# Second attention, second routing and its experts joined into one phase

## What was changed

The two phases become one. The expert programs are called at the end of the attention's programs, and the expert weights and the router's buffers lie in memory that the attention has done with. Projections of batches 0 to 2 stand in the last groups; VectorE copies their rows out of PSUM (ScalarE did), adds the residuals, takes the statistics of the layer norm and normalises batches 0 to 2 (ScalarE did). Factors are taken one group earlier. The router's banks in PSUM differ for layer 1. The core of the diff:

```diff
-NORM_AT = 3
+NORM_AT = 2
+Y_BANK, Z_BANK = (1, 2, 0, 1), (1, 2, 1, 1)
...
+    def early_rows(self, ve, b):
+
+        ve.wait_ge(self.norm.rstd_ready, b + 1)
+        for t in range(b * NI, (b + 1) * NI):
+            last = self.nc.vector.tensor_scalar(self.xn[:, t, :], self.sb["x"][:, t, :], self.norm.mv[:, t, 0:1],
+                                                self.norm.rstd[:, t:t + 1], ALU.subtract, ALU.mult)
+        last.then_inc(self.norm.xn_ready, 1)
...
 # SyncE
-                    if at_step == NORM_AT - 2:
+                    if at_step == NORM_AT - 1:
                         gather_sums(b)
-                    if at_step == NORM_AT - 1:
+                    if at_step == NORM_AT:
                         gather_outputs(b)
...
                 if g == GROUPS - 3:
                     gather_sums(B - 1)
-                if g == GROUPS - 2:
                     gather_outputs(B - 1)
...
             factors_out(B - 1)
             factors_in(B - 1)
+            loaded = sb["experts_in"][1]
+            sp.wait_ge(score_mm, NE * (GROUPS - 4))
+            for dst, name in zip(sb["w_up"][1], ("w1_1", "w3_1")):
+                sp.dma_start(dst[:], dram[name]).then_inc(loaded, 16)
...
+            router.rows_out(sp)
+            experts_sync(sp)
 # GpSimd
             for g in range(GROUPS):
+                if g == GROUPS - 1:
+                    router.norm.deviations(gp, 0)
                 causal(g, 0)
+                if g == GROUPS - 1:
+                    router.norm.deviations(gp, 1)
...
-                    b, n = g // KVH - 1, g % KVH - NORM_AT - 3
+                    b, n = g // KVH - 1, g % KVH - NORM_AT - 2
...
+            router.norm.deviations(gp, 2)
+            router.norm.deviations(gp, 3)
+            experts_gpsimd(gp)
 # VectorE
+            def rows_copied(b):
+                ve.wait_ge(y_mm, b + 1)
+                nc.vector.tensor_copy(y_t(b), PS[:, Y_BANK[b], :].rearrange("p (i d) -> p i d", i=NI)).then_inc(y_ready, 1)
+
             def residual(b):
                 ve.wait_ge(z_mm, b + 1)
                 xb = x_sb[:, b * NI:(b + 1) * NI, :]
-                nc.vector.tensor_tensor(xb, xb, PS[:, 2, :]...
+                nc.vector.tensor_tensor(xb, xb, PS[:, Z_BANK[b], :]...
+                ve.wait_ge(upd_ready, b + 1)
+                router.norm.variances(ch, b)
...
-                if g == GROUPS - 2:
-                    residual(0)
-                    late(1)
-                    factors(B - 1)
-                elif g == GROUPS - 1:
-                    residual(1)
-                    late(2)
-                    last_batch()
-                elif g == GROUPS - 3:
-                    ve.wait_ge(coef_ready, JH)
-                    late(0)
+            ve.wait_ge(coef_ready, JH)
+            factors(B - 1)
+            rows_copied(0)
+            rows_copied(1)
+            late(0)
+            residual(0)
+            rows_copied(2)
+            residual(1)
+            router.early_rows(ve, 0)
+            residual(2)
+            late(1)
+            router.early_rows(ve, 1)
+            last_batch()
+            late(2)
             late(3)
-            residual(2)
+            router.early_rows(ve, 2)
+            router.choose(ve, ch, 0)
             residual(3)
-            ve.wait_ge(upd_ready, B)
+            router.norm.lines(ve, B - 1)
+            router.shared_tail(ve)
+            router.places(ve, ch, 0)
+            router.choose(ve, ch, 1)
+            router.places(ve, ch, 1)
...
+            router.sources(ve, ch)
+            experts_vector(ve)
 # ScalarE
-                if g >= GROUPS - 3 and g < GROUPS - 1:
-                    copy_rows(g - (GROUPS - 3))
             copy_outputs(GROUPS - 1)
-            copy_rows(2)
+            router.modulate(ac, 0)
+            router.modulate(ac, 1)
             ac.wait_ge(late_at_mm, 1)
...
             copy_rows(last)
+            router.modulate(ac, 2)
+            for b in range(B - 1):
+                router.rows_back(ac, b)
+            router.normalise(ac, B - 1)
+            router.modulate(ac, B - 1)
+            router.rows_back(ac, B - 1)
+            router.weights(ac)
+            experts_scalar(ac)
 # TensorE, in the loop
                 rows(2)
+                if g == GROUPS - 2:
+                    second_projection(0)
+                    second_projection(1)
+                if g == GROUPS - 1:
+                    second_projection(2)
                 scores(g, 2)
                 rows(3, 4)
-                if g > GROUPS - 3:
-                    second_projection(g - (GROUPS - 2))
                 scores(g, 3)
                 rows(5)
                 values(g, 0)
                 if g == GROUPS - 3:
                     pe.wait_ge(max_done, NA * GROUPS)
-                if g >= GROUPS - 3 and g < GROUPS - 1:
-                    first_projection(g - (GROUPS - 3))
+                    first_projection(0)
+                    first_projection(1)
+                if g == GROUPS - 2:
+                    first_projection(2)
+                if g == GROUPS - 1:
+                    router.rows_t(pe, 0)
                 rows(6)
                 scores(g, 4)
 # TensorE, behind the loop
             for kb in range(1, NQ):
                 values(GROUPS - 1, kb)
-            first_projection(2)
+            router.rows_t(pe, 1)
             late_transposed(3)
-            second_projection(2)
-            pe.wait_ge(exp_done, NE * GROUPS)
+            router.rows_t(pe, 2)
             late_features()
+            router.logits(pe, 0)
+            router.logits(pe, 1)
             first_projection(3)
+            router.back(pe, 0)
+            router.back(pe, 1)
             second_projection(3)
+            router.logits(pe, 2)
+            router.back(pe, 2)
+            router.ranks(pe, 0)
+            router.rows_t(pe, 3)
+            router.logits(pe, 3)
+            router.back(pe, 3)
+            router.ranks(pe, 1)
+            router.slots(pe)
+            experts_tensor(pe)
```

More of the change, by code:

```diff
@@ L133, with __init__ @@
 class Router:
-    ROWS_T, BACK, LOGITS, RANKS, SLOTS = 2, 3, (1, 7), (4, 5), 6
-    def __init__(self, nc, dram, sb, ps, layer, xn, h_t, enter):
+    ROWS_T, BACK = ((2, 2, 2, 2), (2, 5, 6, 4)), ((3, 3, 3, 2), (2, 5, 6, 4))
+    LOGITS = ((1, 1, 7, 7), (7, 7, 3, 3))
+    RANKS, SLOTS = ((4, 5), (7, 0)), (6, 1)
+    def __init__(self, nc, dram, sb, ps, layer, xn, h_t, h, enter):
         self.nc, self.dram, self.sb, self.ps, self.layer = nc, dram, sb, ps, layer
@@ L151, in __init__ @@
         self.xn, self.h_t = xn, h_t
-        self.h = buf("h", [P, NT, D])
+        self.h = h if layer else buf("h", [P, NT, D])
+        self.rows_bank, self.back_bank, self.logits_bank = self.ROWS_T[layer], self.BACK[layer], self.LOGITS[layer]
+        self.ranks_bank, self.slots_bank = self.RANKS[layer], self.SLOTS[layer]
         self.top = buf("top", [P, NT])
@@ L205, in choose @@
         ve.wait_ge(self.logits_mm, 2 * half + 2)
-        logits = self.ps[:, self.LOGITS[half], 0:HALF * E].rearrange("p (t e) -> p t e", e=E)
+        logits = self.ps[:, self.logits_bank[2 * half], 0:HALF * E].rearrange("p (t e) -> p t e", e=E)
         ch.link(nc.vector.tensor_reduce(self.top[:, t], logits, AX.X, ALU.max))
@@ L231, in places @@
         ve.wait_ge(self.ranks_mm, half + 1)
-        rank = self.ps[:, self.RANKS[half], 0:HALF * E].rearrange("p (t e) -> p t e", e=E)
+        rank = self.ps[:, self.ranks_bank[half], 0:HALF * E].rearrange("p (t e) -> p t e", e=E)
         for k in range(K):
@@ L247, in bases @@
         ve.wait_ge(self.ranks_mm, 2)
-        count = self.ps[:, self.RANKS[1], HALF * E:(HALF + 1) * E]
+        count = self.ps[:, self.ranks_bank[1], HALF * E:(HALF + 1) * E]
         ch.step(nc.vector.memset(self.ones_e[:], 1.0))
@@ L284, in sources @@
         ve.wait_ge(self.slots_mm, 1)
-        slots = self.ps[:, self.SLOTS, 0:K * S].rearrange("p (k s) -> p k s", k=K)
+        slots = self.ps[:, self.slots_bank, 0:K * S].rearrange("p (k s) -> p k s", k=K)
         found = slots[:, 0]
@@ L308, in normalise @@
             return
-        ac.wait_ge(self.norm.line_ready, B)
+        ac.wait_ge(self.norm.line_ready, 1 if self.layer else B)
         for t in range(NT - NI, NT - 2):
@@ L322, in rows_back @@
         ac.wait_ge(self.back_mm, b + 1)
-        self.nc.scalar.copy(self.h[:, b * NI:(b + 1) * NI, :].rearrange("p i d -> p (i d)"), self.ps[:, self.back_bank(b), :]
+        self.nc.scalar.copy(self.h[:, b * NI:(b + 1) * NI, :].rearrange("p i d -> p (i d)"), self.ps[:, self.back_bank[b], :]
                             ).then_inc(self.h_ready, 1)
@@ L342, in rows_t @@
             pe.wait_ge(self.tail_ready, 1)
-        if b >= 1:
+        if b >= 1 and not self.layer:
             pe.wait_ge(self.ht_ready, b)
         for i in range(NI):
-            last = nc.tensor.transpose(self.ps[:, self.ROWS_T, i * P:(i + 1) * P], self.xn[:, b * NI + i, :], self.sb["ident"][:])
```

(128 more changed lines are left out.)

7 lines of the change are left out of this document (1 added, 6 removed).

## What the kernel has to compute

```python
h = _layernorm(x) * (1 + ca) + sa
x = x + ga * _L1_attn_ref(h, ...)      # ends: y = attn @ Wproj; y = transpose(y, (0, 2, 1)).reshape(...); y @ Wproj
h = _layernorm(x) * (1 + cb) + sb
x = x + gb * _L1_ffn_ref(h, ...)
# _L1_ffn_ref, 8 experts, each token goes to two
routing_probs = softmax(x @ gate_w.T)
top_w, top_i = top_k(routing_probs, 2); top_w = top_w / sum(top_w)
for e in range(8):
    hid = silu(x @ w1[e].T) * (x @ w3[e].T)
    out = out + hid @ w2[e].T * gates[:, e:e + 1]
```

## Baseline

| what | value |
|---|---|
| median of 3 runs | 621.21 us (620.04 to 622.11) |
| profiled execution, its own time | 622.64 us |
| its span in the trace | 620.9 us |
| TensorE busy | 506.3 us, 82% |
| VectorE busy | 426.4 us, 69% |
| ScalarE busy | 335.3 us, 54% |
| GpSimd busy | 309.9 us, 50% |
| mean granted TensorE clock | 0.877 of full speed |

### Its profile

How to read it: one execution, slowest core, us unless ns; L and a number is a source line. 1 busy time by engine, 2 the same in 40 slices (tenths; PEclk the granted TensorE clock), 3 DMA queues, 4 the chain that set the end, 5 groups by cost and what they waited for, 6 DMA issues and landing times. The chain is left out here.

```text
span 620.9 us, 12688 instructions
## 1 busy us (share of the span) xinstructions
PE 506.3 (82%) x3814; PEld 347.7 (56%) x3814; DVE 426.4 (69%) x1656; ACT 335.3 (54%) x559; POOL 309.9 (50%) x472
## 2 busy tenths in 40 slices
PE   4978569945487999999999999999455399999970
PEld 3657459942143345444545445445344399999970
DVE  4785747644677799999999999973546555555536
ACT  5645336613634377777777777777142244444423
POOL 2541054338441386665676568664220467677630
PEclk9998669985776599999999999999955599999995
DMA  9400112221753245657635443312191011111205
GB/s 335 173 2 18 51 40 73 66 73 46 151 98 76 36 116 123 127 109 178 150 97 121 109 124 88 92 32 68 37 339 57 25 44 49 48 52 49 48 27 203
DMA packets 90411, 58.18 MB, mean 94 GB/s; under 512 B 72661, under 2 KB 76758, under 8 KB 88458
## 3 DMA queue, kind: packets, MB, share of 16 engines
q1 hardware_dynamic: 81994, 41.31, 26.5%
q0 software_dynamic: 3744, 7.68, 4.8%
q10 hardware_dynamic: 4608, 8.39, 3.8%
HBM read 37.72 MB, written 19.63 MB: 92 GB/s over the span
## 5 line engine op out<-in xcount | busy, mean ns | idle before, releaser
L1678 DVE CUSTOM_DVE_ANT_1 banks<-banks,a_mask 128x480 f32<-128x480 f32 (+14 forms) x480 | 190.5, 460 | 20.7 <-PE banks L1913 18.8
L1804 ACT ACTIVATE a_prob_<-banks 128x1024 f32<-128x1024 f32 x160 | 155.0, 1022 | 49.2 <-PE banks L1927 49.2
L1526 POOL TENSOR_SCALAR_AFFINE_SELECT a_prob_<-a_prob_ 128x512 f32<-128x512 f32 x128 | 80.8, 635 | 80.6 <-ACT a_prob_ L1804 80.6
L1913 PE MATMUL banks<-a_k_u_,a_q_u_ 72*128 72x512 bf16 (+15 forms) x512 | 106.7, 303 | 8.3 <-DMA a_k_u_<-scratch_k_parts 5.3
L1913 PEld LDWEIGHTS banks<-a_k_u_,a_q_u_ 72*128 72x128 bf16 x512 | 65.6, 149 | 78.6 <-DVE a_neg_max_ L1678 37.9
L1927 PE MATMUL banks<-a_q_u_,a_k_x_ 75*128 75x512 bf16 x320 | 100.7, 396 | 5.0 <-DVE a_coef_p L1661 4.4
L1191 PE MATMUL banks<-f_hgt,f_w_now 128*112 128x128 f32 (+1 forms) x808 | 101.8, 278 | 0.0
L952 POOL DMA_INDIRECT f_hg<-scratch_h_rows,r_source x62 | 59.7, 964 | 77.8 <-DVE r_source L292 48.6
L1191 PEld LDWEIGHTS banks<-f_hgt,f_w_now 128*112 128x112 f32 (+1 forms) x808 | 96.3, 185 | 0.0
L1939 PE MATMUL banks<-a_prob_,a_v_g_ 128*32 128x512 f32 (+3 forms) x1024 | 84.7, 448 | 0.4 <-POOL a_prob_ L1526 0.4
L1678 DVE DVE_READ_ACCUMULATOR2_ANT a_neg_max_<- 128x1 f32 x512 | 73.4, 145 | 0.0
(11 more groups left out here) (238 smaller groups left out, 649.0 us busy)
## 6 DMA issues: line engine op xcount, KB each, us to landing
a_q_u_<-scratch_q_parts SPq DMA_DIRECT2D x16, 576.0 KB
scratch_o_rows<-a_o_sb_ ACTq DMA_DIRECT2D x28, 256.0 KB, 2.2
w<-in_w SPq DMA_DIRECT2D x2, 2048.0 KB, 9.9
w<-in_w SPq DMA_DIRECT2D x2, 1792.0 KB, 10.2
scratch_q_parts<-a_part_ SPq DMA_DIRECT2D x24, 128.0 KB
a_k_u_<-scratch_k_parts SPq DMA_DIRECT2D x48, 48.0 KB
scratch_h_rows<-r_h SPq DMA_DIRECT2D x8, 256.0 KB, 2.0
f_back<-scratch_back_rows SPq DMA_DIRECT2D x4, 512.0 KB, 5.1
```

What stands on the lines that cost most here:

```text
L1526: nc.gpsimd.affine_select(out=block_p, in_=block_p, pattern=[[0, JH], [1, P]], compare_op=ALU.is_ge, fill=0.0, base=0, channel_multiplier= ...
L1678: last = nc.vector.tensor_tensor_reduce(out=found, in0=found, in1=mask[:, :, TG - 4 * (t + 1):], scale=-1.0, scalar=-MASKED, op0=ALU.add, ...
L1804: nc.scalar.activation(prob[g % 2][:, 2 * e:2 * e + 2].rearrange("p s j t c -> p (s j) t c"), PS[:, b0:b0 + 2, :].rearrange("p s (j c t) - ...
L1913: last = nc.tensor.matmul(PS[:, a % 3, off:off + width], queries[:, g % 2, :, t], k_u[r][:, :, g % 2 * TG:g % 2 * TG + 4 * (t + 1)], start ...
```

## On the chip

Faster: a run takes 0.63% less time than it did.

The changed kernel takes 618.29 us (median of 12 runs, where the kernel before takes 621.65 us). The medians lie 3.4 us apart. The ratio, which leaves out one run in a slower state (624.59 us), is 0.9937 with a 95% interval from 0.9912 to 0.9961, so the changed kernel is faster by 3.9 us of 621.65 (2.4 to 5.5 us). The profiled executions differ by more: 616.4 us after against 622.64 us before, and the traces tell why.

The account below looks back on a forecast made before the run. VectorE and TensorE bound the attention loop; behind it a serial chain, nothing by throughput. 18.6 us gained, less 12 us (later residual) and 2 us (factors), net about 4 us faster: 617 us, 610 to 623 us in 8 of 10 cases.

Parts of the forecast that it names:

- the gain of 18.6 us behind the residual: From the last residual add to the expert loop's first products: 27.2 us in place of 45.8 us, 18.6 us gained.
- a later residual: Last groups and behind the loop: the residual of batch 3 comes later, put at 12 us, against the gain.
- the wait for VectorE's copies: Last groups: copies stand behind the factors of batch 3, so the second projection waits some 2.5 us.
- The projections and the transposition put into the loop: Last groups: two more projections and a transposition are taken in, 3.3 us.
- 6 us at half clock: Behind the loop: logits, transposes back, VectorE's early rows and last batch's products ahead of the last projection, some 6 us.
- VectorE takes the factors one group earlier, while the sums ... land about 1 us too late for it: Attention loop: sums land about 1 us late for VectorE's earlier factors, 2 us lost over three batches.
- The feared case: Last groups: TensorE waits on VectorE's norm chain, residual 20 us later, kernel near 625 us; chance of slower 0.20.

## Review

### Why the prediction was right, and one step of it wrong

The main cause: the change takes the statistics, normalisation, transposes and logits of batches 0 to 2 off the serial chain between the last residual add of the attention and the first expert products, and this chain falls from 45.6 to 27.1 us. Only some 4 us of these 18.5 us reach the end (3.4 us by the medians, 3.9 us by the ratio), since the residual add itself comes 14.3 us later, counted from the start of the attention (-0.26 + 2.33 + 6.63 + 5.62 us). With the joined phase, early weight loads and early projections kept and only the norm chain put back behind the residual, the kernel took 631.08 us against 621.94 us of the kernel before, and the chain was 45.1 us again.

- Right: the gain of 18.6 us behind the residual (27.2 us in place of 45.8 us were forecast; 27.1 us in place of 45.6 us came). The three batches had been worked off one after the other, with TensorE, ScalarE and VectorE waiting for each other.
- Right in sum: a later residual, forecast as 12 us for the last groups and what follows the loop. It came to 12.25 us: 6.63 us in the last three groups and 5.62 us behind them. In two further traces of kernels with the same order behind the loop the second part was 4.5 us.
- Of the last groups, the wait for VectorE's copies was forecast as 2.5 us, and measured 1.90 us; with the copies ahead of the factors of batch 3 the group lost 2.0 us. The projections and the transposition put into the loop were forecast as 3.3 us by their own durations, and cost 4.6 us: 1.7 us went when the statistics and the transposition were taken out of the loop, and 2.9 us are left for the projections.
- Behind the loop 6 us at half clock were forecast, for logits, transposes and VectorE's rows ahead of the last projection. The clock was mostly as forecast: from the last group to the residual TensorE was granted 0.59 of full clock, where it had 1.00 before and with the norm chain put back. By the timelines the three steps that both kernels have there (batch 3's late features and its two projections) took 5.9 us in place of 3.4 us, so 2.6 us of the delay are steps that were there before, run at the lower level. With both projections of batch 3 ahead of the logits and transposes of the others, the way to the residual fell by 4.8 to 5.9 us. But then VectorE's choice and places for the first half fall behind the residual, and only 0.8 to 2.4 us remain of it.
- Wrong: the step by which "VectorE takes the factors one group earlier, while the sums ... land about 1 us too late for it", 2 us over three batches. The size came out right by luck (2.3 us up to group 28), since the wait stood in another place. VectorE had hardly to wait: for batch 2 its factors began 0.1 us behind the maxima. GpSimd waited, for the same factors on their way back through HBM, 6.3 us in three waits, of which 1.7 and 0.5 us showed in the lengths of groups 13 and 21. With GpSimd's products one group later, and VectorE's factors left early, the stretch was back at its old 201.1 us. The prediction moved one end of a chain by a group and looked at its first link only; the slack was gone at the last link.
- The feared case, in which TensorE waits in order for VectorE's norm chain inside the last groups and the residual comes 20 us later, did not come: the transposition of batch 0 in the last group ran without a wait. A small form of it came behind the loop, where TensorE waited 2.17 us for VectorE's rows of batch 2. In the last groups TensorE also waited 0.44 us for a copy of VectorE, 0.45 us for its late weights and 0.79 us for a mask of GpSimd.

Between the two profiled executions 6.2 us lie, 2.3 us of them ahead of the attention's loop, in steps that are the same in both. Whoever had put the whole difference of the spans down to the change would have overstated it by more than half.

### What to carry to other kernels

Work hoisted over a serial tail is worth the stretch that it leaves, less the delay of the last producer that the tail waits for; both are to be summed, since here 18.5 us went and 14.3 us came back. Moving one step of a round trip through HBM earlier uses up the slack at its far end: look at the engine that consumes what comes back, and put its first use as far behind the issue as it was. When the order on one engine is mended, the next engine's queue decides what arrives (4.8 to 5.9 us gained at the residual, 0.8 to 2.4 us at the experts). Steps put ahead of the awaited one can cost twice: by their own time, and where they or the waits for them go with a lower clock, by the time of the steps that were there before (3.4 us became 5.9 us here).

### What the runs showed of the hardware that was not expected

The stretch from the attention's first product for the maxima to the end of group 0 differs by 2.7 us between runs of code that is the same up to there, 44.4 us in the trace of the changed kernel and 41.8 us in that of the kernel with GpSimd's products one group later. Busy time by stretch shows TensorE at 1.2 GHz throughout in the first (0.50) and partly at 2.4 GHz in the second (0.66). All six traces divide in this way: 44.2 to 44.7 us where 0.50 was granted, 41.8 to 41.9 us where it was 0.66.

```profile
192.00:212.00 20.00, 19.06 (x76) 7.43 (x80) 15.27 (x75) 7.92 (x9) 6.80 (x15) 0.50 0.35 79
```

```profile
192.00:212.00 20.00, 17.68 (x87) 7.55 (x88) 16.90 (x81) 9.50 (x11) 6.85 (x15) 0.66 0.35 79
```

Group 13 varies too, though GpSimd waits 3.0 to 3.2 us for its factors in each of the four traces with the wait: the group took 8.73, 8.69, 11.80 and 8.57 us, and 7.07 us in the trace where the wait was taken away. In the run with 11.80 us, that with VectorE's copies ahead of the factors, the clock fell inside the group, behind that wait; in the other four 1.00 was granted throughout it.

```profile
297.00:300.00 3.00, 2.07 (x18) 1.14 (x10) 2.65 (x13) 2.52 (x3) 1.24 (x2) 1.00 0.39 118
300.00:303.00 3.00, 2.33 (x13) 0.88 (x14) 1.06 (x7) 0.00 (x0) 2.77 (x8) 0.80 0.01 0
303.00:306.00 3.00, 3.00 (x13) 1.38 (x11) 2.59 (x16) 2.05 (x2) 2.58 (x4) 0.50 0.09 8
```

A single profile is thus good to some 3 us here, and differences below that are read from the stretches, not from the spans.
